# Third attention in a new order, an earlier weight load, and the experts' sums joined with the second layer's scores

### What is the reference?

```python
x = x + L0_xattn(layernorm(x), ctx, mask)
x = x + L0_ffn(layernorm(x), ...)      # mixture of 32 experts plus one shared expert
x = x + L1_xattn(layernorm(x), ctx, ctx, Wh, wg_w, wo_w, ...)
...
def L0_ffn(x):                         # x is already normalized
    ...
    shared = silu(x @ shared_gate) * (x @ shared_up) @ shared_down
    return out + shared                # out: weighted sum of each token's 4 experts
def L1_xattn(x, k, v):
    ...                                # scores of all sequences are summed, then decayed
    W = relu(x @ wg_w)
    return W * Y @ wo_w
def L2_xattn(q, kv, seg_id):           # 16 heads; 64 queries and 64 keys per sequence
    q_c = q @ W_dq
    q_nope, q_rope = q_c @ W_uq, rope(q_c @ W_qr)
    scores = (q_nope . k_nope + q_rope . k_rope) * scale
    scores = where((k_ids <= seg_id) & (k_ids >= seg_id - 8), scores, -1e30)
    return softmax(scores) @ v @ W_o
```

### What does the change do?

Four parts. (1) The third attention: ScalarE normalizes, with x * rstd + shift, up to three tiles ahead; transposes and compression of tile t + 2 and the queries of tile t + 1 run in step t; the mask is made between maxima and sums; rotation and its sum are handed on in quarters of the heads, reading and projection in halves. (2) The first mixture's shared weights are loaded during the first attention, into space that later holds quantized weights. (3) The separate stage of the experts' sums and the finish_stats behind it are gone: the scores' stage loads four tiles at a time, in a ring of two; GpSimd sums them, VectorE adds them to x and takes mean and variance, GpSimd raises to the power -1/2, and VectorE normalizes. (4) One intermediate of the quantization is kept in BF16.

```diff
-def finish_stats(nc, c, tag, eps=LN_EPS):
+def finish_stats(nc, c, tag, eps=LN_EPS, shift=None):
...
+            if shift is not None:
+                nc.vector.scalar_tensor_tensor(out=shift, in0=c.mean[:, :], scalar=-1.0, in1=c.rstd[:, :],
+                                               op0=ALU.mult, op1=ALU.mult)
 # stage_l0_attention, SyncE
             for n in range(1, CH):
                 load_x(n)
+            for dst, src in c.first_weights:
+                sp.dma_start(dst, src).then_inc(s["f_weights"], 16)
 # stage_l0_ffn
-            for dst, src in ((wg, c.d["g0w"]), (wgu[:, :, 0:FS0], c.d["s0g"]),
-                             (wgu[:, :, FS0:2 * FS0], c.d["s0u"]), (wd, c.d["s0d"])):
-                sp.dma_start(dst[:, :, :], src.rearrange("(k p) n -> p k n", p=P)).then_inc(s["b_weights"], 16)
...
-            pe.wait_ge(s["b_weights"], 80)
 # stage_l1_scores; stage_add_experts and finish_stats "st2" are removed
-        below = sb("below_q", [P, FT2 * D]); ...
+        below = sb("below_q", [P, FT2 * D], BF16); ...
 # SyncE
+            def load(g):
+                wait(sp, "m_summed", g + 1 - MR)
+                for a, dst in enumerate((c.gate1[:, some(g), :], second[:, g % MR, :, :])):
+                    sp.dma_start(dst, c.moe[a][0:N, :].rearrange("(n p) d -> p n d", p=P)[:, some(g), :]).then_inc(
+                        s[f"m_loaded{g % MR}"], 16)
+
+            load(0)
             sp.dma_start(wg[:, :, :], ...)
+            load(1)
...
+            for g in range(2, GR):
+                load(g)
 # GpSimd
+            def total_of(g):
+                pool.wait_ge(s[f"m_loaded{g % MR}"], 32 * (g // MR) + 32)
+                nc.gpsimd.tensor_tensor(c.gate1[:, some(g), :], c.gate1[:, some(g), :], second[:, g % MR, :, :],
+                                        ALU.add).then_inc(s["m_summed"], 1)
+
+            def power(g):
+                pool.wait_ge(s["m_var"], g + 1)
+                nc.gpsimd.tensor_tensor(c.rstd[:, some(g)], ve[:, some(g)], c.minus_half[:, 0:WIDE],
+                                        ALU.pow).then_inc(s["m_rstd"], 1)
+
+            total_of(0)
+            total_of(1)
+            for g in range(GR):
+                power(g)
+                if g + 2 < GR:
+                    total_of(g + 2)
 # VectorE
+            def add(g):
+                dve.wait_ge(s["m_summed"], g + 1)
+                flat = lambda ap: ap.rearrange("p t d -> p (t d)")
+                v.tensor_tensor(flat(c.x[:, some(g), :]), flat(c.x[:, some(g), :]), flat(c.gate1[:, some(g), :]),
+                                ALU.add).then_inc(s["m_added"], 1)
+                dve.wait_ge(s["m_added"], g + 1)
+                tiles = range(WIDE * g, WIDE * g + WIDE)
+                for t in tiles:
+                    last = v.bn_stats(c.bn[:, t, :], c.x[:, t, :])
+                mch.link(last)
+                for t in tiles:
+                    last = v.bn_aggr(mv[:, t, :], c.bn[:, t, :])
+                mch.link(last)
+                v.tensor_scalar(ve[:, some(g)], mv[:, some(g), 1], LN_EPS, None, ALU.add).then_inc(s["m_var"], 1)
+
+            add(0)
             for i in range(0, NT // WIDE):
+                if i + 1 < GR:
+                    add(i + 1)
+                dve.wait_ge(s["m_rstd"], i + 1)
                 for j, t in token_loop(i, WIDE):
                     dve.wait_ge(s["feat_ready"], freed(t))
-                    normalize(nc, c, xn[:, j, :], t).then_inc(s["xn_ready"], 1)
+                    v.tensor_scalar(xn[:, j, :], c.x[:, t, :], mv[:, t, 0:1], c.rstd[:, t:t + 1],
+                                    ALU.subtract, ALU.mult).then_inc(s["xn_ready"], 1)
 # stage_l2_attention, TensorE
-            run(pe, front, back, scores)
+            def step(t, j, left=3):
+                if left > 1:
+                    queries(t + 1, 1 - j)
+                if left > 2:
+                    features(t + 2, j)
+                turn(t, j, 0)
+                if left > 2:
+                    compress(t + 2, j)
+                    pe.wait_ge(s["qc_copied"], ready(t + 2))
+                turn(t, j, 1)
+                read(t, j)
+                project(t, j)
+                if left > 1:
+                    scores(t + 1, 1 - j)
 # ScalarE
-                    front(2 * i + j + 1, 1 - j)
-                    exponent(2 * i + j, j)
-                    back(2 * i + j, j)
-                    nope(2 * i + j + 1, 1 - j)
+            def norm(t):
+                if t >= NT:
+                    return
+                act.wait_ge(s["feat_ready"], freed(t))
+                nc.scalar.activation(xn[:, t % 2, :], c.x[:, t, :], ACT.Identity, bias=c.shift[:, t:t + 1],
+                                     scale=c.rstd[:, t:t + 1]).then_inc(s["xn_ready"], 1)
...
+            for t in range(NT):
+                j = t % 2
+                exponent(t, j)
+                features(t + 2)
+                turned(t, j, 0)
+                compress(t + 2)
+                turned(t, j, 1)
+                read(t, j)
+                nope(t + 1, 1 - j)
+                values(t + 1, 1 - j)
+                norm(t + 3)
 # GpSimd, rope_add
-                for n in range(2):
-                    pool.wait_ge(s["rope_done"], halves(t, n))
-                    hs = slice(8 * n, 8 * n + 8)
-                    nc.gpsimd.tensor_tensor(q[64:P, j, hs, :], q[64:P, j, hs, :], rot[64:P, j, hs, :],
+                for m in range(4):
+                    pool.wait_ge(s["rope_done"], quarters(t, m))
+                    nc.gpsimd.tensor_tensor(q[64:P, j, four(m), :], q[64:P, j, four(m), :], rot[64:P, j, four(m), :],
                                             ALU.add).then_inc(s["rope_added"], 1)
 # VectorE
-                front(t + 1, 1 - j)
                 for n in range(2):
                     maxima(t, j, n)
+                window(t + 1, 1 - j)
                 for n in range(2):
                     sums(t, j, n)
-                for n in range(2):
-                    rope(t + 1, 1 - j, n)
+                rope(t + 1, 1 - j)
                 back(t, j)
```

More of the change, by code:

```diff
@@ L1088, in _ @@
                     finish(g - 2)
[L1091 to L1121, removed]
 def stage_l1_scores(nc, c):
@@ L1763, in stage_l2_attention, with quarters, four @@
                       "nope_copied rope_done rope_added kv_ready key_ready scores_ready max_ready shifted_ready exp_ready sum_ready prob_ready turned_ready "
-                      "turned_copied read_ready read_copied out_ready x_done drop_chain masked summed add_chain")
+                      "turned_copied read_ready read_copied out_ready x_done drop_chain masked summed")
         def bank(j, n): return c.bank[4 * j + n]
         block = ctx.enter_context(nc.Block())
[L1769 to L1782, removed]
         def halves(t, n):
             return 2 * t + n + 1 + 2 * CREDIT
+        def quarters(t, m):
+            return 4 * t + m + 1 + 4 * CREDIT
         def heads(n):
             return slice(n * HP, n * HP + HP)
+        def four(m):
+            return slice(4 * m, 4 * m + 4)
+        feat = lambda j: bank(j, 3)[:, 0:D]
+        down = lambda j: bank(j, 3)[0:QC, D:D + P]
         @block.gpsimd
@@ L1806, in softmax @@
             def softmax(t, j):
-                pool.wait_ge(s["rope_added"], halves(t, 1))
+                pool.wait_ge(s["rope_added"], quarters(t, 3))
                 for n in range(2):
@@ L1821, in rope_add, with features, compress, queries @@
                 pool.wait_ge(s["prob_ready"], halves(t - 1, 1))
-                for n in range(2):
-                    pool.wait_ge(s["rope_done"], halves(t, n))
-                    hs = slice(8 * n, 8 * n + 8)
-                    nc.gpsimd.tensor_tensor(q[64:P, j, hs, :], q[64:P, j, hs, :], rot[64:P, j, hs, :],
+                for m in range(4):
+                    pool.wait_ge(s["rope_done"], quarters(t, m))
+                    nc.gpsimd.tensor_tensor(q[64:P, j, four(m), :], q[64:P, j, four(m), :], rot[64:P, j, four(m), :],
                                             ALU.add).then_inc(s["rope_added"], 1)
-            run(pool, key_copy, softmax, rope_add)
+            key_copy(0, 0)
+            rope_add(0, 0)
+            with pool.Fori(0, NT // 2 - 1) as i:
+                for j in range(2):
+                    key_copy(2 * i + j + 1, 1 - j)
+                    softmax(2 * i + j, j)
+                    rope_add(2 * i + j + 1, 1 - j)
+            key_copy(NT - 1, 1)
+            softmax(NT - 2, 0)
+            rope_add(NT - 1, 1)
+            softmax(NT - 1, 1)
         @block.tensor
         def _(pe):
-            def front(t, j):
+            def features(t, j):
                 pe.wait_ge(s["xn_ready"], ready(t))
-                pe.wait_ge(s["read_copied"], freed(t))
-                transpose_tile(nc, c, bank(j, 0), xn[:, j, :]).then_inc(s["feat_ready"], 1)
+                transpose_tile(nc, c, feat(j), xn[:, j, :]).then_inc(s["feat_ready"], 1)
+            def compress(t, j):
```

(137 more changed lines are left out.)

76 lines of the change are left out of this document (43 added, 33 removed).

### Where does the old version spend its time?

One profiled execution on the slowest core, in us unless ns is written; L12 is line 12 of the kernel. 1 busy time (PEld: TensorE's weight loads), 2 busy tenths in 40 slices (PEclk: granted clock), 3 DMA queues, 4 the chain that ended last, 5 costly groups with the idle time before them and its releaser, 6 DMA issues. The chain is left out here.

```text
span 2521.4 us, 46716 instructions
## 1 busy us (share of the span) xinstructions
PE 1936.9 (77%) x16094; PEld 1436.2 (57%) x16128; DVE 1624.4 (64%) x3599; ACT 961.7 (38%) x2471; POOL 1169.9 (46%) x1477
## 2 busy tenths in 40 slices
PE   6969552597914777777776999499999997469995
PEld 5869321585714666666664666356666664147773
DVE  7946612566497888888885445488888884533336
ACT  4722310142233434343432222146666665223331
POOL 4710055323383454554553222358887885172331
PEclk8979666798967999999998999879999999789997
DMA  6721065204740000000000000144444441222336
GB/s 197 237 63 43 9 184 167 93 6 116 98 134 1 0 0 0 0 0 0 0 0 1 1 1 1 36 107 105 106 112 102 108 106 52 53 103 76 110 105 219
DMA packets 155592, 179.91 MB, mean 71 GB/s; under 512 B 39452, under 2 KB 136908, under 8 KB 150796
## 3 DMA queue, kind: packets, MB, share of 16 engines
q1 hardware_dynamic: 145596, 155.33, 23.2%
q0 software_dynamic: 9808, 22.20, 2.9%
HBM read 117.55 MB, written 59.33 MB: 70 GB/s over the span
## 5 line engine op out<-in xcount | busy, mean ns | idle before, releaser
L2616 DVE TENSOR_REDUCE mx<-bank 128x2 f32<-128x512 f32 x512 | 320.6, 678 | 88.2 <-PE bank L2478 88.0
L2582 ACT ACTIVATE e<-bank 128x512 f32<-128x512 f32 x512 | 269.1, 606 | 133.4 <-PE bank L2498 133.4
L2410 POOL TENSOR_TENSOR es<-e 128x256 f32<-128x256 f32 x384 | 271.0, 729 | 89.1 <-ACT e L2582 88.5
L1825 POOL TENSOR_TENSOR q_l<-q_l,rot_l 64x1024 f32<-64x1024 f32 x64 | 150.4, 2351 | 185.9 <-DVE rot_l L1969 185.9
L2478 PE MATMUL bank<-k,q 72*128 72x256 bf16 x1024 | 204.2, 284 | 33.1 <-DMA k<-k_parts 33.0
L2498 PE MATMUL bank<-q,k 74*128 74x256 bf16 x1024 | 195.7, 275 | 5.8 <-DMA q<-rows 3.2
L1866 PE MATMUL bank<-wvo,rd_l 128*128 128x256 f32 x512 | 119.1, 386 | 37.2 <-ACT rd_l L1924 37.2
L2478 PEld LDWEIGHTS bank<-k,q 72*128 72x128 bf16 x1024 | 92.3, 100 | 94.0 <-issue 51.0
L2515 PE MATMUL bank<-e,val 128*32 128x256 f32 x2048 | 140.0, 391 | 3.1 <-ACT nd L2577 0.6
L1844 PE MATMUL bank<-qcT,wq_abs 96*128 96x128 f32 x1024 | 128.2, 286 | 11.2 <-ACT qcT L1894 11.2
L2985 PE MATMUL bank<-w,hT 88*128 (+1 forms) x412 | 115.6, 406 | 25.9 <-ACT hT L3010 25.9
(11 more groups left out here) (428 smaller groups left out, 5045.0 us busy)
## 6 DMA issues: line engine op xcount, KB each, us to landing
q<-q_parts SPq DMA_DIRECT2D x32, 576.0 KB
k<-k_parts SPq DMA_DIRECT2D x96, 192.0 KB
got<-rows SPq DMA_DIRECT2D x71, 128.5 KB, 2.1
rows<-no_row SPq DMA_DIRECT2D x1, 9088.0 KB
moe_rows<-zero_a SPq DMA_DIRECT2D x16, 512.0 KB, 3.1
w<-in_e0w SPq DMA_DIRECT2D x16, 512.0 KB, 3.8
moe_in<-moe_rows SPq DMA_DIRECT2D x16, 512.0 KB, 7.8
parts_y<-y SPq DMA_DIRECT2D x32, 256.0 KB, 4.7
```

The costliest lines, as they stand in the source:

```text
L1825: nc.gpsimd.tensor_tensor(q[64:P, j, hs, :], q[64:P, j, hs, :], rot[64:P, j, hs, :], ALU.add).then_inc(s["rope_added"], 1)
L2410: nc.gpsimd.tensor_tensor(es[:, n, :], e[:, n, 0, :], e[:, n, 1, :], ALU.add).then_inc(s["sum_ready"], 1)
L2582: nc.scalar.activation(e[:, slot(i, r), :, :].rearrange("p k n -> p (k n)"), scoresT(r)[:, :], ACT.Exp).then_inc(s["exp_ready"], 1)
L2616: v.tensor_reduce(mx[:, a.n, 0, at:at + 2], scores(r)[:, :].rearrange("p (a n) -> p a n", a=2), AX.X, ALU.max, negate=True).then_inc(s["ma ...
```

### How fast was the old version?

| | us |
|---|---|
| median of 3 runs (2533.39 to 2547.88) | 2538.83 |
| the profiled execution's own time | 2523.43 |
| its span | 2521.4 |
| TensorE busy | 1936.9 (77%) |
| VectorE busy | 1624.4 (64%) |
| GpSimd busy | 1169.9 (46%) |
| ScalarE busy | 961.7 (38%) |
| third attention: first and last projection matmul begin | 806.6 and 1367.7 |
| second layer's scores: transposes of the last three rounds begin | 510.71, 518.39, 526.08 |
| first mixture: weight load issued, first gate matmul begins | 145.8, 157.5 |

### Faster or slower?

New time over old: 0.9606, so faster.

| | before | after |
|---|---|---|
| median, us (4 runs each) | 2537.66 (2533.39 to 2547.88) | 2440.65 (2428.22 to 2446.59) |
| the profiled execution's own time, us | 2523.43 | 2441.31 |
| VectorE busy, us | 1624.4 | 1602.8 |
| ScalarE busy, us | 961.7 | 983.6 |
| TensorE busy, us | 1936.9 | 1937.0 |

The ratio is 0.9606 (95% interval 0.9558 to 0.9653): 97 us less, at the same work on TensorE. The profiled execution of before happened to be 14 us under its median, so the two traces differ by 82 us only; those 14 us lie in the last layer's experts and are looked at with the first experiment.

The account below looks back on a forecast made before the run. VectorE's work per third-attention step, about 14.4 us plus handovers, with TensorE about equal, was taken to set a 15.4 us step. Attention 78, joined stage 21 and early weights 6 sum to 105 us: 2434 us, between 2408 and 2472.

Parts of the forecast that it names:

- VectorE has about 14.4 us of work left in a step, and a step takes 15.4.: Third attention: VectorE keeps about 14.4 us plus a few handovers, TensorE comes to about the same; step put at 15.4 us.
- 31 steps, each 2.5 us shorter, give 78 us.: Third attention: the step falls from 17.94 to 15.4 us, 2.5 us less in 31 steps, 78 us.
- The normalization leaves VectorE (0.8 to 1.2 us), the mask goes into a gap, the queries are ready before the rotation.: Third attention: ScalarE normalizes three tiles ahead, saving VectorE 0.8 to 1.2 us; mask made while VectorE waits for exponentials; queries ready early.
- The joined stage gives 25 us and loses 4 again: Before the second layer's scores: TensorE starts near 444, not 469.6, giving 25 us; VectorE's overfull rounds cost about 4; net 21.
- The early weights give 6 us.: First mixture: starts about 6 us sooner, of the 11.7 us between the weights' issue and the first gate matmul.
- The way to a slower kernel: Third attention: compression's copy holds TensorE before the second turned half, each step grows 1 us, 2543 us; slower given 0.03.

Follow-up runs that it names:

- the first experiment: The kernel before with only the third attention's new order (new stage_l2_attention and the shift in finish_stats): 2471.23 us, ratio 0.9724 against the kernel before.

### Why was the prediction right, and where its terms were off?

The prediction said 2434 us, between 2408 and 2472; 2440.65 was measured, 97 us less than before where 105 were forecast. The main cause is the one it named: with the third attention's new order alone the kernel took 2471.23 us, 68.5 less than before, and the stretch from the stage's first to its last projection shrank from 561.1 to 490.5 us. The other parts together brought the remaining 30.6 us. That the sum came so close is partly luck: the attention gave 7 us less than forecast and the joined stage 6 us more.

- *VectorE has about 14.4 us of work left in a step, and a step takes 15.4.* The step came, its parts were off: in a step of 15.40 us at the full clock VectorE is busy for 14.67, and steps of 15.38 and 15.58 us alternate. The work is 0.3 us more than forecast; the mask's second instruction alone took 0.92 us beside GpSimd's subtraction, where it took 0.28 before. The handovers, for which the prediction left 1.0 us without a working, took 0.7.
- *31 steps, each 2.5 us shorter, give 78 us.* Mis-sized: 70.6 us. The sum took the full clock for every step, because the kernel before had it there in the rows that were read. In the changed kernel six of the 31 steps took 16.65 to 16.68 us, at a granted clock of 0.90 (every step of 15.4 to 15.6 us had 1.00), and the first 18.94 (18.75 before). Six times 1.2 us make about the 7 us that are missing. The timeline of the changed kernel shows one of the six (L1884 the turned halves, L1893 the reading, L2067 VectorE's sum), and the busy time the granted clock:

```profile
837.82 0.66 PE L1884 MATMUL bank<-const_sb,sc_l 128*128 128x128 f32 x4 [1.32 <-POOL sc_l L1835]
...
839.44 0.83 PE L1884 MATMUL bank<-const_sb,sc_l 128*128 128x128 f32 x4 [0.53 <-ACT qcT L1967]
840.06 3.44 PE L1893 MATMUL bank<-scT_l,kv 128*128 128x256 f32 x8
...
847.11 0.42 DVE L2067 TENSOR_TENSOR x_all<-bank,x_all 128x256 f32 x1 [1.12 <-PE bank L1901]
```

```profile
838.00:842.00 4.00, 3.47 (x17) 2.90 (x17) 3.89 (x7) 1.33 (x3) 2.25 (x3) 0.72 0.00 0
...
846.00:850.00 4.00, 4.00 (x78) 3.55 (x77) 2.64 (x5) 1.52 (x6) 1.89 (x3) 1.00 0.00 0
```

  TensorE waits 1.32 and 0.53 us for the turned halves, the granted clock is 0.72 as a mean over 4 us, so that TensorE runs at the lower of its two levels for a part of them, the reading takes 3.44 us in place of 2.02, and VectorE waits 1.12 us for the projection. The same two waits, 1.32 and 0.53 us, stand in the step of 15.40 us at a granted clock of 1.00, so they alone do not bring the clock down. From 800 to 1240 us the waits for the projection number six, as many as the slow steps:

```profile
DVE x_all L2067 <- PE bank L1901: 6.7, 6, 1.1
```

  That the clock has two levels that follow how busy TensorE has lately been, 1.2 and 2.4 GHz, is what the Trainium skill says (TensorE: Matmul & The Clock Gate, Part 1); the trace agrees on the levels, since the same queries took 7.01 us at one time and 3.83 at another in a kernel that does one tile's transposes, compression and queries one behind the other, while what brings the clock down is not shown by any run here.
- *The normalization leaves VectorE (0.8 to 1.2 us), the mask goes into a gap, the queries are ready before the rotation.* Mis-sized, and one piece short. With the normalization back on VectorE, two tiles ahead, its instruction took 0.40 us; the 0.74 to 1.25 us of the old trace were those of an instruction beside GpSimd's addition of 2.35 us. Four pieces carry the step, and each one undone alone lengthens it: the normalization (16.0 us at the full clock, 29.1 us more in the stretch, of which 31 times 0.54 make 17 and lost clock the rest), the look-ahead of transposes and compression (16.33 and 16.52 at the full clock, 68.3 more in the stretch), the mask in the gap (16.37 and 16.59 at the full clock, 31.3 more), and GpSimd's addition in quarters (16.78 and 17.08 at the full clock, 41.5 more). The prediction gave the quarters no price, and at the full clock they were worth more than the look-ahead. The shares do not add up to the 2.4 us between 17.9 and 15.5: as long as one piece is missing, VectorE or TensorE waits at that place and the others are worth less.
- *The joined stage gives 25 us and loses 4 again, because VectorE gets more than a round's work where it also quantizes.* The gain was 27.7 us (43.2 to 15.4 from the load to the first transposes), and the loss 0.6 (65.9 to 66.5 from there to the end of the stage). TensorE sets the rounds there, busy for 64.92 of 65.90 us before and 65.22 of 66.50 after, and VectorE's work, 26.45 us before and 45.91 after, fitted beside it. The loss was assumed, and it did not come. That the gain is overlap was shown: with the stages separate and the sums four tiles wide the kernel took 2468.87 us, 28.2 more, and 44.6 us from load to transposes.
- *The early weights give 6 us.* The first gate matmul came 18.6 us after the last scores of the first attention, where it came after 25.2: 6.6 us. But the first attention itself ended 3.3 us later in this trace (135.6 for 132.3). In the five other kernels with the same early load it ended at 132.4, 132.8 and 132.8, or at 135.7 and 135.9; in the other one without it, at 132.5. So it is open whether the load costs the attention 3 us in some executions. The first gate matmul began at 151.7 to 154.3 us in the six kernels with the load and at 157.5 and 157.6 in the two without: the weights bring 3.2 to 5.9 us, in this trace 3.3.
- *The way to a slower kernel: TensorE held by the compression's copy ahead of the second turned half, 1 us a step.* The wait exists, 0.53 us above, but at the full clock VectorE is the later one: in no step of 15.4 to 15.6 us does it wait for the projection.

The sum from the traces is 70.6 + 27.7 - 0.6 + 6.6 = 104.3 us; the first attention's 3.3 us and another 3.3 us in stages that were not changed take it to 97.7, and the medians differ by 97.0. This counts the stages up to the end of the third attention. (The two traces differ by 82 us, as the profiled execution of before was 15.8 us quicker behind the third attention, and 14 us under its median as a whole.) Why the clock falls in some steps and not in their neighbours, which have the same order of work, stays open: no run here held the clock.

### What carries over to other kernels?

In a loop whose engines hand one tile around, cost a reordering by the busiest engine's own work in a step plus its handovers; that gave 15.4 us here, and it came, though the work was 0.3 us more and the handovers 0.3 less. Do not read the price of an instruction from a row in which another engine works beside it: the normalization had 1.24 us there and took 0.40 with GpSimd all but idle. Then look for every wait that would be the next one: a handover in halves, a mask in the wrong place or queries that hang on the transposes of the same step each cost 0.95 to 1.5 us a step by themselves, so the last missing piece hides what the others brought. Two stages with a barrier between them are worth joining when the second can start on the first quarter of the data (27.7 us here); wider instructions in the separate stage brought nothing (44.6 us from load to transposes, 43.2 with narrow ones).

### What did the runs show of the hardware?

- The order of a loop changes the clock that it is granted. Before, one stretch of 37.4 us out of 14 in the third attention showed a granted clock under 0.99 (0.92); in the changed kernel five of 14 stretches of 32.7 us did (0.90 to 0.96), although TensorE was busy for a larger share of the time, and with the normalization on VectorE all 14 did (0.89 to 0.95). The shorter step is not the reason by itself: with the mask behind the sum, steps of 16.4 us and more, all 12 stretches of 33 us did (0.90 to 0.98), and with GpSimd's addition in halves, steps of 16.8 us and more, four of 12 (0.95).
- Additions of two tiles in SBUF on VectorE and GpSimd stretch each other: 1.23 to 1.93 us and up to 3.35 on VectorE, 2.34 to 3.2 us on GpSimd. The Trainium skill (SBUF — State Buffer, SBUF: two separate sides) says that the two engines share a pair of ports, that the one that comes first holds it for its whole instruction, and that an instruction of VectorE with two inputs in SBUF needs it against one of GpSimd that reads SBUF; the trace agrees that both lose time. One instruction of the mask, 128x64 with two inputs in SBUF, took 0.28 us behind the sum, where GpSimd was all but idle, and 0.92 beside GpSimd's subtraction.
- GpSimd's power of 128x4 elements took 1.03 to 2.07 us, as long as or longer than its subtraction over 128x512 (1.04).
